# One fixed instruction list per engine for the state space stage and the start of the fp8 attention

## What was changed

The loop over sequences in the state space stage is replaced by one written-out list of steps for each engine, which also holds the first steps of the fp8 stage (`first.…`), up to the score maxima of its first unit. The second scan is interleaved with them. Softplus and decays are made for each sequence by itself. The scaled inputs are shared out anew: VectorE makes levels 0 and 1 of the first sequence and 1, 2, 4, 5 of the second, GpSimd the others. VectorE makes `own_part` of the first sequence and seven of the fourteen adds into `ssm_y` (levels 0, 3, 4, 5, 6 of the first sequence, 4 and 6 of the second). The projections of the first sequence move from the end of the MLP stage into the list, those of x before those of B and C, that of z after the first decays. The masking product lies in banks of its own (`pO`), not in `pC`. The splitting of pieces 4 to 7 (VectorE: 3 to 7) of the projection weights moves into the first attention units of turn 1.

```diff
-    VECTOR_LEVELS = 4
-    xd_pool = sem("xd_pool", LEVELS - VECTOR_LEVELS)
+    VECTOR_INPUTS = {1: (0, 1,), 2: (1, 2, 4, 5,)}
+    POOL_INPUTS = {b: tuple(l for l in range(LEVELS) if l not in VECTOR_INPUTS[b]) for b in VECTOR_INPUTS}
+    xd_vector, xd_pool = sem("xd_vector"), sem("xd_pool")
...
+    def own_part(eng, b):
+
+        eng.wait_ge(s["xs_in"], now(b, 0))
+        eng.wait_ge(s["own_done"], now(b, 0))
+        eng.tensor_tensor(heads(y[:, b % 2, :]), heads(xs[:]), per_head(own[:, b - 1]), ALU.mult)\
+            .then_inc(s["y0_done"], 1)
+
+    def add_term(eng, b, l):
+
+        if l == 0:
+            eng.wait_ge(s["y0_done"], now(b, 0))
+        else:
+            eng.wait_ge(y_added, now(b, 0, LEVELS, l - 1))
+        eng.wait_ge(term_done, now(b, 0, LEVELS, l))
+        eng.tensor_tensor(y[:, b % 2, :], y[:, b % 2, :], term[:, in_turn(b % 2, l), :], ALU.add)\
+            .then_inc(y_added, 1)
 
...
-        def steps(m, side, attend, front, back, first):
-            if attend:
-                for l in range(LEVELS):
-                    if l == 0:
-                        pool.wait_ge(s["y0_done"], now(m, 0))
-                    else:
-                        pool.wait_ge(y_added, now(m, 0, LEVELS, l - 1))
-                    pool.wait_ge(term_done, now(m, 0, LEVELS, l))
-                    pool.tensor_tensor(y[:, side, :], y[:, side, :], term[:, in_turn(side, l), :], ALU.add)\
-                        .then_inc(y_added, 1)
...
+        prep.pool_chunks(pool, 8)
+        prep.pool_chunks(pool, 9)
+        scaled(1, 2)
+        scaled(1, 3)
+        scaled(1, 4)
+        scaled(1, 5)
+        add_term(pool, 1, 1)
+        add_term(pool, 1, 2)
+        scaled(1, 6)
+        pool_rms(1)
+        own_part(pool, 2)
+        scaled(2, 0)
+        pool_norm(1)
+        scaled(2, 3)
+        first.opened()
+        first.input_rstd()
+        add_term(pool, 2, 0)
+        first.context_rstd()
+        add_term(pool, 2, 1)
+        first.stream_sum(0)
+        scaled(2, 6)
+        first.stream_sum(1)
+        add_term(pool, 2, 2)
+        first.keys_rstd(2)
+        add_term(pool, 2, 3)
+        first.stream_sum(2)
+        first.queries_rstd(0)
+        first.keys_rstd(3)
+        add_term(pool, 2, 5)
+        pool_rms(2)
+        first.queries_rstd(1)
+        first.stream_sum(3)
+        pool_norm(2)
+
...
+        project_x(pe, 1)
+        project_dt(pe, 1)
+        project_bc(pe, 1)
+        convolve_x(pe, 1, 0)
+        convolve_x(pe, 1, 1)
+        convolve_x(pe, 1, 2)
+        convolve_x(pe, 1, 3)
         env.xa_stage.left(pe)
+        transpose_x(pe, 2)
+        convolve_bc(pe, 1)
+        spans_of(1)
+        bc_product(1)
+        project_x(pe, 2)
+        project_dt(pe, 2)
+        project_z(pe, 1)
+        level(1, 0)
+        convolve_x(pe, 2, 0)
+        level(1, 1)
+        level(1, 2)
+        project_bc(pe, 2)
+        level(1, 3)
+        level(1, 4)
+        level(1, 5)
+        convolve_bc(pe, 2)
+        level(1, 6)
+        convolve_x(pe, 2, 1)
+        convolve_x(pe, 2, 2)
+        convolve_x(pe, 2, 3)
+        bc_product(2)
+        project_z(pe, 2)
+        transpose_gated(1)
+        spans_of(2)
+        project_out(1)
+        first.opened()
+        first.context_keys(0)
+        level(2, 0)
+        first.context_keys(1)
+        level(2, 1)
+        level(2, 2)
+        first.input_turned()
+        first.context_values(0)
+        level(2, 3)
+        first.keys_turned(0)
+        level(2, 4)
+        first.project_keys(2)
+        first.keys_turned(1)
+        first.context_values(1)
+        first.project_queries(0)
+        first.project_keys(3)
+        level(2, 5)
+        level(2, 6)
+        first.keys_turned(2)
+        first.project_queries(1)
+        first.keys_turned(3)
+        first.project_values(2)
+        transpose_gated(2)
+        first.queries_turned(0)
+        project_out(2)
+        first.queries_turned(1)
+        first.project_queries(2)
+        first.scores()
+        first.project_values(3)
...
+        make_diagonals(act, 2, 3)
+        copy_x(act, 1)
+        exp_a(act)
+        scale_out_weights()
+        copy_projected(act, 1)
+        make_diagonals(act, 3, 4)
+        exp_dt(act, 1)
+        prep.scalar_chunks(act, 9)
+        copy_bc(act, 1)
+        log_dt(1)
+        silu_x(1)
+        prep.scalar_chunks(act, 10)
+        copy_x(act, 2)
+        silu_bc(1)
+        decays_of(1)
+        prep.scalar_chunks(act, 11)
+        copy_projected(act, 2)
+        prep.mean_context_weights(act, 0)
+        prep.mean_context_weights(act, 1)
+        exp_dt(act, 2)
+        prep.centre_context_weights(act, 0)
+        copy_bc(act, 2)
+        log_dt(2)
+        prep.scalar_chunks(act, 12)
+        silu_z(1)
+        silu_bc(2)
+        prep.centre_context_weights(act, 1)
+        silu_x(2)
+        squares_of(1)
+        silu_z(2)
+        copy_gated(1)
+        decays_of(2)
+        normalised(1)
+        first.opened()
+        first.keys_squared(0)
+        first.proj_high(0)
+        first.keys_squared(1)
+        first.input_in()
+        first.keys_in(0)
+        first.values_in(0)
+        first.keys_squared(2)
+        first.keys_in(1)
+        first.proj_high(1)
+        first.queries_squared(0)
+        first.keys_squared(3)
+        first.values_in(1)
+        first.proj_high(2)
+        first.keys_in(2)
+        first.queries_squared(1)
+        squares_of(2)
+        copy_gated(2)
+        first.keys_in(3)
+        first.queries_in(0)
+        first.values_in(2)
+        first.proj_high(3)
+        first.queries_in(1)
+        normalised(2)
+        first.queries_squared(2)
+        first.values_in(3)
...
+        prep.vector_means(dve, 9)
+        softplus(1)
+        negative_a(dve)
+        prep.vector_low(dve, 10)
+        softplus_end(1)
+        x_by_dt(1)
+        prep.vector_low(dve, 11)
+        masked(1)
+        own_of(1)
+        scaled(1, 0)
+        biased_dt(dve, 2)
+        scaled(1, 1)
+        own_part(dve, 1)
+        terms(1, 0)
+        add_term(dve, 1, 0)
+        terms(1, 1, 2)
+        softplus(2)
+        terms(1, 3, 4)
+        add_term(dve, 1, 3)
+        terms(1, 5)
+        add_term(dve, 1, 4)
+        add_term(dve, 1, 5)
+        terms(1, 6)
+        add_term(dve, 1, 6)
+        gate(1)
+        prep.vector_low(dve, 12)
+        softplus_end(2)
+        masked(2)
+        x_by_dt(2)
+        own_of(2)
+        prep.vector_low(dve, 13)
+        scaled(2, 1)
+        residual(1)
+        scaled(2, 2)
+        scaled(2, 4)
+        first.opened()
+        first.input_stats()
+        terms(2, 0)
+        first.input_centred()
+        scaled(2, 5)
+        terms(2, 1, 2)
+        first.stream(0)
+        first.keys_scaled(0)
+        first.stream(1)
+        first.stream_rounded(0)
+        first.keys_scaled(1)
+        first.proj_low(0)
+        terms(2, 3)
+        first.stream_rounded(1)
+        first.stream(2)
+        first.keys_scaled(2)
+        terms(2, 4)
+        add_term(dve, 2, 4)
+        first.stream_rounded(2)
+        terms(2, 5)
+        first.queries_scaled(0)
+        terms(2, 6)
+        first.keys_scaled(3)
+        add_term(dve, 2, 6)
+        gate(2)
+        first.proj_low(1)
+        first.stream(3)
+        first.queries_scaled(1)
+        residual(2)
+        first.stream_rounded(3)
+        first.proj_low(2)
+        first.maxima()
...
-    REST = range(4, UNITS)
+    KEY_BANKS = lambda n: (pJB, pJA, pH, pP)[n]
+    VALUE_BANKS = lambda n: (pP, pH, pJB, pJB)[n]
+    HIGH_AT, LOW_AT = {0: (4,), 1: (5,), 2: (6,), 3: (7,)}, {0: (3,), 1: (4, 5), 2: (6, 7)}
...
-                if not attend and front and j > 3:
-                    proj_low(j - 1)
-                if not attend and front and j == UNITS - 1:
-                    proj_low(j)
+                if attend and not back:
+                    for c in LOW_AT.get(j, ()):
+                        proj_low(c)
```

More of the change, by code:

```diff
@@ L1415, in run @@
             mlp_tail()
-            env.first_dt(dve)
         return early, run
@@ L1584, in copy_x @@
     def copy_x(act, b):
-        act.wait_ge(s["xT_ps"], x_turned(b))
+        act.wait_ge(s["xT_ps"], now(b, 0))
         act.activation(xT[:, b - 1],
@@ L1603, in project_x @@
     def project_x(pe, b):
+        pe.wait_ge(s["xT_in"], now(b, 0))
         pe.wait_ge(s["xs_in"], now(b - 1, 0))
@@ L1614, in convolve_bc @@
         pe.wait_ge(s["bc_raw"], now(b, 0))
+        pe.wait_ge(s["bc_in"], now(b - 1, 0))
         pe.wait_ge(diag_ready, 2)
@@ L1634, in project_z @@
     def project_z(pe, b):
+        pe.wait_ge(s["z_in"], now(b - 1, 0))
         for k in range(KT):
@@ L1643, in first_turned, with project_dt @@
         transpose_x(pe, 1)
[L1645 to L1649, removed]
+    def project_dt(pe, b):
+        pe.wait_ge(s["xT_in"], now(b, 0))
+        pe.wait_ge(s["dt_biased"], now(b - 1, 0))
+        for k in range(KT):
```

(178 more changed lines are left out.)

607 lines of the change are left out of this document (189 added, 418 removed).

## The program it belongs to

```python
# state space layer (H = 64 heads of 8, N = 128, one chunk of Q = 128 tokens)
zxbcdt = x @ W_in.T                       # z, xBC, dt_raw
xBC = silu(causal_conv(xBC, conv_w))      # xs, B, C
dt = softplus(dt_raw + dt_bias); a = dt * -exp(A_log); cum = cumsum(a)
M = (C @ B.T) * exp(cum_i - cum_j) * dt_j # lower triangle, per head
y = M @ xs + D * xs
yz = y * silu(z)
out = (yz * rsqrt(mean(yz * yz) + EPS) * norm_w) @ W_out.T
...
# fp8 attention
ln_out = ln(x)
q, k, v, qx = [fp8_linear(ln_out, w, scale) for each]   # input rounded to fp8 per stream
q, k, qx, kx = ln per head; kx, vx = cond @ w_kv_x.T
core = softmax(q k) v; xout = softmax(qx kx) vx
out = fp8_round(concat(core, xout)) @ wproj.T
```

## Where the time went without the edit

| | before |
|---|---|
| time, median of 3 executions | 371.97 us (370.7 to 372.63) |
| time of the profiled execution | 372.46 us |
| its span on the slowest core | 370.5 us (the 8 cores: 359.8 to 370.5) |
| busy: TensorE / VectorE / ScalarE / GpSimd | 294.1 / 268.3 / 214.1 / 169.3 us |
| chain that ended last, by engine | PE 52%, DVE 18%, ACT 14%, POOL 8%, issue 5%, DMA 2% |

### One profiled run, no edit

How to read it: one execution, slowest core, us unless ns; L and a number is a source line. 1 busy time by engine, 2 the same in 40 slices (tenths; PEclk the granted TensorE clock), 3 DMA queues, 4 the chain that set the end, 5 groups by cost and what they waited for, 6 DMA issues and landing times.

```text
span 370.5 us, 5036 instructions; the slowest of 8 cores (359.8 to 370.5 us)
## 1 busy us (share of the span) xinstructions
PE 294.1 (79%) x1302; PEld 189.0 (51%) x1302; DVE 268.3 (72%) x569; ACT 214.1 (58%) x749; POOL 169.3 (46%) x196
## 2 busy tenths in 40 slices
PE   0796799499999998449899577757678999999951
PEld 0453356256666654127877233423346676777730
DVE  3147768989676699996487976744555888678995
ACT  4443356245455646558968633447778787788500
POOL 0205745541614333213076987423232888677601
PEclk9899878768888888656888759687999999999995
DMA  6999900000008532107320044111100000000000
GB/s 145 303 309 299 305 17 0 0 1 2 1 1 232 200 101 80 46 2 199 142 59 1 14 127 113 58 57 57 57 2 1 1 2 0 4 0 2 0 3 28
DMA packets 18524, 27.51 MB, mean 74 GB/s; under 512 B 2752, under 2 KB 12992, under 8 KB 17984
## 3 DMA queue, kind: packets, MB, share of 16 engines
q1 hardware_dynamic: 18496, 27.19, 24.7%
HBM read 26.92 MB, written 0.26 MB: 73 GB/s over the span
## 4 chain that ended last, share of the span: by engine, by line
PE 52%; DVE 18%; ACT 14%; POOL 8%; issue 5%; DMA 2%; SPq 0%; POOLq 0%; DVEq 0%; ACTq 0%
PE xa_pY L1035 5%; PE xa_pS L939 4%; PE xa_pO L1001 4%; PE xa_pJA L914 4%; POOL ssm_y L1723 3%; PE fa_pS L2402 3%; PE xa_pJB L914 3%; PE fa_pH L2451 2%; POOL fa_rs L2236 2%; PE ssm_pL L1762 2%; PE fa_pO L2345 2%; PE fa_pJA L2300 2%; DMA la_w_qkv<-in_la_wqkv 2%; PE la_pQK L452 2%; PE fa_pJB L2300 2%
## 5 line engine op out<-in xcount | busy, mean ns | idle before, releaser
L280 POOL TENSOR_TENSOR all_shared_weights<-all_shared_weights,prep_mean 128x1024 f32<-128x1024 f32 x10 | 19.4, 1938 | 49.2 <-DVE prep_mean L274 49.2
L2236 POOL TENSOR_TENSOR fa_rs<-fa_rs,all_minus_half 128x4 f32<-128x4 f32 x22 | 22.8, 1034 | 1.7
L2233 POOL TENSOR_TENSOR fa_rs<-fa_ms,all_eps5w 128x4 f32<-128x4 f32 x22 | 4.6, 209 | 40.0 <-ACT fa_q_junk L2499 23.9
L1723 POOL TENSOR_TENSOR ssm_y<-ssm_y,ssm_term 128x512 f32<-128x512 f32 x14 | 20.1, 1439 | 5.7 <-DVE ssm_term L1964 5.1
L2521 ACT ACTIVATE fa_pS<-fa_pS,fa_nb 128x128 f32<-128x128 f32 x64 | 22.6, 378 | 0.0
L2506 ACT ACTIVATE fa_qT<-fa_pH,all_fa_head_vec 128x512 f32<-128x512 f32 x16 | 12.4, 777 | 17.1 <-PE fa_pH L2451 17.1
L1762 PE MATMUL ssm_pL<-ssm_xd,ssm_cb 128*128 128x512 f32 x28 | 18.6, 789 | 4.4 <-DVE ssm_xd L1533 4.4
L914 PE MATMUL xa_pJA<-all_shared_weights,xa_xT 128*128 128x512 f32 x32 | 20.1, 761 | 0.6 <-ACT xa_xT L1187 0.6
L2402 PEld LDWEIGHTS fa_pS<-fa_kT,fa_qT 128*128 128x128 f32 x128 | 15.5, 191 | 8.4 <-ACT fa_qT L2506 7.9
L939 PE MATMUL xa_pS<-all_shared_weights,xa_qT 128*128 128x256 f32 x64 | 18.5, 441 | 1.4 <-ACT xa_qT L1151 1.4
L1035 PE MATMUL xa_pY<-xa_wo,xa_oT 128*128 128x256 f32 x64 | 18.8, 445 | 0.8 <-ACT xa_oT L1166 0.8
(11 more groups left out here) (385 smaller groups left out, 892.2 us busy)
## 6 DMA issues: line engine op xcount, KB each, us to landing
all_shared_weights<-in_fa_w SPq DMA_DIRECT2D x12, 512.0 KB, 6.6
fa_cat<-in_fa_wproj SPq DMA_DIRECT2D x8, 512.0 KB, 3.8
all_shared_weights<-in_xa_wq SPq DMA_DIRECT2D x1, 2048.0 KB, 16.5
xa_wo<-in_xa_wo SPq DMA_DIRECT2D x1, 2048.0 KB, 23.5
all_shared_weights<-in_fa_wkvx SPq DMA_DIRECT2D x1, 2048.0 KB, 12.3
all_shared_weights<-in_xa_wkv SPq DMA_DIRECT2D x1, 1024.0 KB, 11.8
fa_w_q<-in_mlp_gate SPq DMA_DIRECT2D x1, 1024.0 KB, 13.7
fa_w_q<-in_mlp_up SPq DMA_DIRECT2D x1, 1024.0 KB, 15.8
```

What stands on the lines that cost most here:

```text
L280: pool.tensor_tensor(chunk_heads(n), chunk_heads(n), mean[:, n, :].unsqueeze(2).to_broadcast([P, 2 * HEADS, HD]), ALU.add)\
L1723: pool.tensor_tensor(y[:, side, :], y[:, side, :], term[:, in_turn(side, l), :], ALU.add)\
L2236: pool.tensor_tensor(rs[:, j % 2, cols], rs[:, j % 2, cols], env.mhalf[:, cols], ALU.pow)\
```

## A guess before measuring

The order of work, no engine, was taken to bound the 90.1 us stretch: 80 us after the change, minus 10, with 2 us back in the attention units, net minus 8, from 371.97 to 364 us, between 355 and 372.5.

## Measured

Run time went down by 4.7%.

The kernel takes 353.96 us (median of 4 executions, 353.4 to 355.61), 372.3 us before in the same comparison; the ratio is 0.9529, with a 95% interval of 0.9463 to 0.9594. Some executions of each kernel run in a second, slower state, in which cores of one die show a lower granted clock; the ratio leaves these out, the medians do not.

What follows compares the result with a forecast made beforehand.

Steps and rivals of the forecast that it cites:

- the order of the lists, and no single engine: First state-space projections to first fp8 score maxima: order bounds these 90.1 us; TensorE is busy for only 70.97.
- some 10 us of waits stay on top of TensorE's 71 us: Same stretch after the change: with a fixed order some 10 us of waits stay, so 80 us for the 90.1.
- VectorE's work near 68 us: Same stretch: seven adds (5 us) and a second softplus (2 us) take VectorE from 61 us to about 68.
- Splitting the adds as a source of the gain: Second scan waits for GpSimd's adds (five took 8.39 us; a VectorE term 0.69), so the change splits them.
- the pieces of projection weights moved into the attention units give 2 us back: First attention units: four weight chunks now lie there and cost 2 us of the 10 gained.
- The way to the other side, 377 us: VectorE's one fixed list makes scan and fp8 steps wait: 90 us stay, late chunks cost 5; slower 0.13.

## Looking back

### Why the prediction was right in its direction and too small

The main cause of the measured outcome: the first steps of the fp8 attention (the ramp) now run beside the second scan. With that one thing undone, and all other parts of the change kept, the way from the last product of the MLP stage to the first score maxima grew from 77.0 to 87.1 us (93.0 before the change; medians of the cores), and the kernel took 365.47 us in the better of two executions, in place of 353.96. So some 10 of the 16 us that this way lost are its work. The remaining 6 us were not isolated by a run. With the ramp moved back, the marks place them: the second scan starts at 45.5 in place of 48.7 us (3.2), takes 11.3 us from there to its gate (the product with silu(z) that closes a scan) in place of 12.6 (1.3), and from its gate to the maxima 30.2 in place of 31.6 us (1.4); which reorderings earn them stays open.

Point by point:

- That the order of the lists, and no single engine, bounds the stretch from the first state space projections to the first maxima: right. TensorE's work stayed at 70 us, while the stretch fell from 90.1 to 73.8 us.
- The step that failed: that with a fixed list some 10 us of waits stay on top of TensorE's 71 us, which gave 80 us for this stretch. It took 73.8 us, and TensorE's waits fell from 19.1 to 3.9 us. The 10 us were a guess at what a fixed list loses; nothing in the trace of before gave that size. The step also counted on an engine that does not set the length: where the same lists ran at a granted clock of 0.95 in place of 0.81, TensorE was busy for 62.9 us and waited for 10.8, and the stretch took 73.6 us. What could have been read in the old trace: in the 32.8 us after the second gate VectorE, ScalarE and GpSimd were each busy for less than 60% and TensorE for 67%, and in the 22.5 us of the first scan TensorE for 77%. The two chains fitted into one another up to a few us above the busy time of the fullest engine: 3.9 us above TensorE's 69.9 at 0.81, 8.1 us above VectorE's 65.5 at 0.95. That the steps of one fill the waits of the other is how these numbers read. For this stretch the better estimate was the busy time of its fullest engine (71 us) plus a few microseconds.
- VectorE's work near 68 us: 65.4 measured, a small miss.
- Splitting the adds as a source of the gain: wrong, as far as was measured. With all adds back on GpSimd, at 1.27 us each in place of 0.69, the maxima came 0.9 us later (1.1 against an execution with about the same granted clock, 0.90 to 0.95) and the end not later at all (186.7 against 187.1 us). Executions of that kernel with lower clocks took up to 360.66 us and were not traced, so what the adds are worth there stays open. With the seven adds on VectorE as the only edit to the old kernel, the maxima came 2.6 us later, and the second scan, which the prediction saw waiting for GpSimd's adds, took 13.5 us from its first term to its gate in place of 12.6. For the first scan the old trace had shown the reason: its sum was complete at 208.3 us on GpSimd, and its gate started at 214.25, behind other work of VectorE.
- That the pieces of projection weights moved into the attention units give 2 us back: the way from the first maxima to the end is 110.1 us in both kernels, so measured from that mark nothing was given back. But the ramp also delivers the second and third score products earlier, a lead of 20.6 us at the third, and most of the extra 4 us is lost by the sixth. Where VectorE's half of the last piece was moved one unit later, the sixth product came at least 1.4 us earlier. So the late pieces do hold the sixth product; the end came 1.2 us earlier there, no more than cores of one kernel differ (with the adds back on GpSimd, 108.8 us from the maxima to the end at a clock of 0.97, 110.1 to 110.2 at 0.94), so what they cost in the end stays open.
- The way to the other side, 377 us, by VectorE holding up both stages: it did not come about. VectorE is busy for 65.4 of 73.8 us there, close to TensorE's 69.9, yet the interleaved steps found their place.

Of the 18.3 us between the medians, 16.0 are this stage. The slowest cores of the two profiled executions differ by 16.7 us: the changed one began the last MLP product 1.9 us earlier (165.4 against 167.25) and needed 14.8 us less from there on (188.4 against 203.2). Its way is the longest of the eight; the median of the cores is 187.1. What differs ahead of that product goes with the granted clock, which was 0.93 on one core and 0.77 on another in the same stretch of the kernel before.

### What to carry to other kernels

Where two chains of short dependent steps follow one another and no engine is full in either, look for what the second chain needs from the first. Here it was the output of sequence 1, which lay behind work for sequence 2 in the lists. Bring that forward and interleave the two on every engine: here the stretch came within 4 to 8 us of the busy time of its fullest engine. Check at more than one granted clock which engine that is; here it was TensorE at 0.81 and VectorE at 0.95, with the same length. Nearly halving the time of a step, as with the adds in the old order, was worth nothing while its consumer stood further back in its engine's list.

### What the runs showed of the hardware

VectorE instructions that start just after a GpSimd instruction can last until that one ends. In the changed kernel (timeline):

```profile
190.00 2.62 POOL L1540 TENSOR_TENSOR ssm_y<-ssm_y,ssm_term 128x512 f32<-128x512 f32 x2 [3.72 <-DVE ssm_term L2020]
190.22 0.69 DVE L2020 TENSOR_TENSOR ssm_term<-ssm_pL,ssm_dec 128x512 f32<-128x512 f32 x1 [0.36 <-PE ssm_pL L1761]
...
205.13 2.23 DVE L271 SCALAR_TENSOR_TENSOR fa_w_kv<-all_shared_weights,all_fa_in_scale,fa_w_kv 128x512 bf16<-128x512 f32 x2
205.35 1.45 POOL L1530 TENSOR_TENSOR ssm_y<-ssm_xs,ssm_own 128x512 f32<-128x512 f32 x1 [1.47 <-DVE ssm_own L2003]
...
217.96 1.26 POOL L1540 TENSOR_TENSOR ssm_y<-ssm_y,ssm_term 128x512 f32<-128x512 f32 x1
218.01 1.29 DVE L2736 TENSOR_SCALAR fa_xe<-fa_xb 128x256 uint16<-128x256 uint16 x1
```

The `fa_xe` step takes 0.22 us in the median of its eight, and 1.29 us here, where it ends 0.08 us after GpSimd's add. A term of the scan, which reads one input from PSUM, kept 0.69 us beside such an add (at 190.22 us, GpSimd's adds running from 190.00 to 192.62). The same shows in a chunk of weights: it took 1.41 us for its two products at 200.62 us, and 2.23 us at 205.13, where GpSimd worked from 205.35 to 206.80. The Trainium skill, page "SBUF — State Buffer", section "SBUF: two separate sides", states that VectorE and GpSimd share a pair of ports as an exclusive lock, held for a whole instruction, when VectorE runs in a two-port mode or reads two inputs from SBUF while GpSimd reads SBUF. These rows agree: the short step waits out the add, the one with a PSUM input does not. In which mode the short step ran, the trace does not tell.
